# Expert matrices over 128 partitions, second products ahead of the next turn, one pair's matrices ahead of the scatter

**Profiler page.** One profiled execution on the slowest core, in us unless ns is written; L12 is line 12 of the kernel. 1 busy time (PEld: TensorE's weight loads), 2 busy tenths in 40 slices (PEclk: granted clock), 3 DMA queues, 4 the chain that ended last, 5 costly groups with the idle time before them and its releaser, 6 DMA issues.

```text
span 744.8 us, 10864 instructions
## 1 busy us (share of the span) xinstructions
PE 531.2 (71%) x3752; PEld 340.8 (46%) x3771; DVE 325.8 (44%) x1119; ACT 219.2 (29%) x776; POOL 124.6 (17%) x157
## 2 busy tenths in 40 slices
PE   1969897657628747787777968989799354675664
PEld 1646553435516532455445536969544111243332
DVE  5289789999981451221112145756453000000001
ACT  1355456675733201332332312525140000000000
POOL 0051744586740050000000220000000000000000
PEclk9977886756757958998899979999788787888889
DMA  8300000001000059999997139100000999999995
GB/s 195 113 1 1 0 1 0 2 0 35 0 0 2 4 162 303 314 291 274 282 293 251 36 102 416 43 1 0 0 1 26 427 423 425 417 408 412 412 412 212
DMA packets 39924, 124.65 MB, mean 167 GB/s; under 512 B 5724, under 2 KB 18552, under 8 KB 35784
## 3 DMA queue, kind: packets, MB, share of 16 engines
q1 hardware_dynamic: 38984, 122.54, 45.8%
q0 software_dynamic: 896, 1.58, 0.7%
HBM read 119.77 MB, written 4.33 MB: 167 GB/s over the span
## 4 chain that ended last, share of the span: by engine, by line
PE 38%; DMA 22%; DVE 20%; SPq 8%; issue 6%; ACT 5%; POOL 2%; DVEq 0%; ACTq 0%; POOLq 0%
PE bank L611 34%; DMA arena<-in_fc 15%; DMA OT<-expert_rows 4%; DVE arena L1476 3%; SPq L480 3%; DVE arena L1504 2%; SPq L525 2%; ACT arena L1145 2%; DVE arena L1508 2%; PE bank L980 2%; POOL expert_rows L598 1%; SPq L482 1%; DMA arena<-in_w2e 1%; DVE arena L1556 1%; SPq L476 1%
## 5 line engine op out<-in xcount | busy, mean ns | idle before, releaser
L611 PE MATMUL bank<-arena,OT 128*64 128x192 f32 (+2 forms) x640 | 84.7, 435 | 0.9 <-DVE OT L1698 0.5
L611 PE MATMUL bank<-arena,v 128*32 128x384 f32 x384 | 44.4, 630 | 34.8 <-DMA arena<-in_fc 34.8
L611 PE MATMUL bank<-cstb 128*128 128x512 bf16 (+1 forms) x228 | 61.6, 425 | 5.2 <-issue 3.0
L1284 ACT ACTIVATE OT<-bank,v 128x64 f32<-128x64 f32 x192 | 41.0, 345 | 82.0 <-PE bank L877 82.0
L611 PE MATMUL bank<-arena,L 128*32 128x192 f32 x768 | 43.4, 387 | 27.8 <-DMA arena<-in_fc 26.7
L611 PEld LDWEIGHTS bank<-arena,OT 128*64 128x64 f32 (+1 forms) x640 | 50.0, 152 | 22.5 <-issue 20.1
L611 PE MATMUL bank<-arena,qf 64*128 64x257 f32 (+1 forms) x144 | 40.1, 558 | 17.8 <-ACT qf L1099 9.6
L611 PEld LDWEIGHTS bank<-arena,L 128*32 128x32 f32 x768 | 27.2, 128 | 43.5 <-DMA arena<-in_fc 32.3
L611 PE MATMUL bank<-PT,v 128*64 128x128 f32 (+1 forms) x192 | 23.3, 385 | 29.3 <-ACT PT L1099 29.3
L611 PEld LDWEIGHTS bank<-arena,v 128*32 128x32 f32 x384 | 14.5, 138 | 64.5 <-DMA arena<-in_fc 39.0
L611 PEld LDWEIGHTS bank<-cstb 128*128 128x128 bf16 (+1 forms) x247 | 25.3, 108 | 38.8 <-issue 16.9
(11 more groups left out here) (335 smaller groups left out, 963.8 us busy)
## 6 DMA issues: line engine op xcount, KB each, us to landing
arena<-in_fc SPq DMA_DIRECT2D x32, 1152.0 KB, 12.0
arena<-in_fc SPq DMA_DIRECT2D x64, 576.0 KB, 12.0
arena<-in_w2e SPq DMA_DIRECT2D x31, 576.0 KB, 5.2
arena<-in_w1e SPq DMA_DIRECT2D x31, 384.0 KB, 4.5
arena<-in_w1e SPq DMA_DIRECT2D x62, 96.0 KB, 4.6
expert_rows<-hb SPq DMA_DIRECT2D x1, 1536.0 KB, 10.7
OT<-expert_rows SPq DMA_DIRECT2D x16, 96.0 KB, 5.8
expert_out<-neg SPq DMA_DIRECT2D x16, 96.0 KB, 3.5
```

Source lines behind the costliest of these rows:

```text
L611: return nc.tensor.matmul(o, l, r, start=start, stop=stop, **kw)
L1284: nc.scalar.activation(hT[p % 2][:, m, r], bank[:, 2 + 2 * (p % 2) + m // 3, at:at + R], ACT.Gelu, bias=b1t[:, m, 2 * p + g:2 * p + g + 1] ...
```

**Starting point.**

- time, median of 3 runs: 744.33 us
- the profiled execution's own time: 746.62 us
- its span in the profile: 744.8 us
- TensorE, VectorE, ScalarE, GpSimd busy: 71%, 44%, 29%, 17% of the span
- mean granted TensorE clock: 0.821 of full speed
- read from memory: 119.77 MB
- chain that ended last: TensorE 38%, DMA 22%, VectorE 20%, SyncE's issuing 8%

**Task.**

```python
D, E, TOP_K, D_FF = 192, 16, 2, 768
logits = einsum('bld,ed->ble', x, Wr)
probs = softmax(logits)
top_p, top_idx = top_k(probs, TOP_K)
gate_e = ...            # top_p spread over the 16 experts, zero elsewhere
def step(y, (W1e, b1e, W2e, b2e, ge)):
    h = gelu(einsum('bld,df->blf', x, W1e) + b1e)
    out = einsum('blf,fd->bld', h, W2e) + b2e
    return y + ge[..., None] * out
y = scan(step, zeros, experts)
return x + y
```

**Change tried.** The rows in `expert_rows` become 256 numbers wide: the first 128 of a token and then each of the other 64 twice in a row. GpSimd writes this copy (`xnd`) before the scatter. The lower 64 rows of the first matrix of an expert now lie over 128 partitions, each row cut into two halves on neighbouring partitions, by one transfer where there were two of 64 partitions. TensorE turns 128 + 128 columns instead of 128 + 64 + 64, and VectorE makes two masked copies of the second half with a vector that is 1 on even or on odd partitions. In the loop the second product of pair p is moved ahead of the turn of pair p+2, on TensorE and on VectorE. One pair's matrices instead of two are issued ahead of the wait for the scatter, and three instead of two behind the rows.

```diff
-    xs = nc.dram_tensor("expert_rows", (MT * R, D), F32).ap()
+    xs = nc.dram_tensor("expert_rows", (MT * R, 2 * P), F32).ap()
...
+        xnd = flat(L)[:, 0:TILES * 2 * P].rearrange("p (t n) -> p t n", t=TILES)
+        xgT = flat(OT0)[...].rearrange("p (k n) -> p k n", k=3)
+        parity = sb("parity", [P, 2])
...
             sp.dma_start(xs.rearrange("(t p) d -> p t d", p=P),
-                         hb[:, 0, :].unsqueeze(1).to_broadcast([P, MP, D])).then_inc(s_xz, 16)
+                         hb[:, 0:2, :]....to_broadcast([P, MP, 2 * P])).then_inc(s_xz, 16)
...
                 sp.dma_start(w1a[n], of(w1d[:, 0:P, :])).then_inc(s_ew[n // 2], 16)
-                for half in range(2):
-                    sp.dma_start(w1b[n][R * half:R * half + R, :],
-                                 of(w1d[:, P:D, half * (FF // 2):(half + 1) * (FF // 2)])).then_inc(s_ew[n // 2], 16)
+                sp.dma_start(w1b[n], w1d[ds(e, 1), P:D, :].rearrange("e p (a f) -> (e p a) f", a=2)).then_inc(s_ew[n // 2], 16)
...
             sp.wait_ge(s_eid, 1)
-            for p in range(2):
-                pair_weights(p)
+            pair_weights(0)
             sp.wait_ge(s_scat, 16 * TOPK * TILES)
             for p in range(NB):
                 tokens(p)
-            for p in range(2, NB):
+            for p in range(1, NB):
                 pair_weights(p)
...
-            pool.wait_ge(s_xz, 16)
+            pool.wait_ge(s_xn, 2 * TILES)
+            nc.gpsimd.tensor_copy(xnd[:, :, 0:P], xn[:, :, 0:P]).then_inc(s_xz, 1)
+            nc.gpsimd.tensor_copy(xnd[:, :, P:2 * P].rearrange("p t (n a) -> p t n a", a=2),
+                                  xn[:, :, P:D].unsqueeze(3).to_broadcast([P, TILES, R, 2])).then_inc(s_xz, 1)
+            pool.wait_ge(s_xz, 18)
             pool.wait_ge(s_pos, 1)
...
-                                                 xn[0:rows(t), t, :], None).then_inc(s_scat, 16)
+                                                 xnd[0:rows(t), t, :], None).then_inc(s_scat, 16)
...
                 nc.tensor.transpose(bank[:, 6, 0:P], xg[p % NB][:, 0:P], ident)
-                nc.tensor.transpose(bank[0:R, 6, P:2 * P], xg[p % NB][:, P:D], ident)
-                mm(bank[R:P, 6, P:2 * P], xg[p % NB][:, P:D], ident).then_inc(s_gxps, 1)
+                nc.tensor.transpose(bank[:, 6, P:2 * P], xg[p % NB][:, P:2 * P], ident).then_inc(s_gxps, 1)
...
-                for g in range(2):
-                    r = slice(R * g, R * g + R)
-                    for half in range(2):
-                        q = slice(R * half, R * half + R)
-                        i = mm(bank[r, half, 0:FF // 2], xgT[q, 1, r], w1b[n + g][q, :], False, True)
+                for half in range(2):
+                    for g in range(2):
+                        r = slice(R * g, R * g + R)
+                        i = mm(bank[r, half, 0:FF // 2], xgT[:, 1 + half, r], w1b[n + g], False, True)
...
                     fc1(p + 1)
+                fc2(p)
                 if p + 2 < MP:
                     turn_tokens(p + 2)
-                fc2(p)
...
-                nc.vector.tensor_copy(xgT, bank[:, 6, 0:2 * P].rearrange("p (k n) -> p k n", k=2)).then_inc(s_gx, 1)
+                nc.vector.tensor_copy(xgT[:, 0, :], bank[:, 6, 0:P])
+                for half in range(2):
+                    i = ts(xgT[:, 1 + half, :], bank[:, 6, P:2 * P], parity[:, half:half + 1], None, ALU.mult)
+                i.then_inc(s_gx, 1)
...
                     hidden_rows(p + 1)
+                expert_out(p)
                 if p + 2 < MP:
                     turn_tokens(p + 2)
-                expert_out(p)
```

More of the change, by code:

```diff
@@ L224, in vit_tower @@
         hT = [flat(OT0)[:, n * MF * P:(n + 1) * MF * P].rearrange("p (m n) -> p m n", m=MF) for n in range(2)]
-        xg = [flat(OT0)[:, 2 * MF * P + n * D:2 * MF * P + (n + 1) * D] for n in range(NB)]
-        xgT = flat(OT0)[:, 2 * MF * P + NB * D:2 * MF * P + NB * D + 2 * P].rearrange("p (k n) -> p k n", k=2)
+        xg = [flat(OT0)[:, 2 * MF * P + n * 2 * P:2 * MF * P + (n + 1) * 2 * P] for n in range(NB)]
+        xnd = flat(L)[:, 0:TILES * 2 * P].rearrange("p (t n) -> p t n", t=TILES)
+        xgT = flat(OT0)[:, 2 * MF * P + NB * 2 * P:2 * MF * P + NB * 2 * P + 3 * P].rearrange("p (k n) -> p k n", k=3)
+        parity = sb("parity", [P, 2])
         b1s = flat(v0)[0:E, 0:FF]
@@ L448, in _ @@
             sp.dma_start(xs.rearrange("(t p) d -> p t d", p=P),
-                         hb[:, 0, :].unsqueeze(1).to_broadcast([P, MP, D])).then_inc(s_xz, 16)
+                         hb[:, 0:2, :].rearrange("p a d -> p (a d)")[:, 0:2 * P].unsqueeze(1).to_broadcast([P, MP, 2 * P])).then_inc(s_xz, 16)
             def failures(t):
@@ L536, in _ @@
             nc.gpsimd.memset(h[:, TILES - 1, :], 0.0).then_inc(s_cleared, 1)
-            nc.gpsimd.memset(hb[:, 0, :], 0.0).then_inc(s_cleared, 1)
+            nc.gpsimd.memset(hb[:, 0:2, :], 0.0).then_inc(s_cleared, 1)
             nc.gpsimd.memset(am[:, :], 0.0).then_inc(s_cleared, 1)
@@ L849, in turn_tokens @@
                 last_odd = MT // 2 - 1
-                pe.wait_ge(s_ew[p % NB], 144 * (p // NB) + (80 if p == last_odd else 144))
+                pe.wait_ge(s_ew[p % NB], 112 * (p // NB) + (64 if p == last_odd else 112))
                 if p:
@@ L1599, in _ @@
             nc.vector.tensor_copy(onesb[:, :], const("ones"))
+            nc.vector.tensor_reduce(parity[:, :], ident.rearrange("p (n a) -> p a n", a=2), AX.X, ALU.add)
             link(tt(square[:, :], ident[0:E, 0:E], const("iota", E), ALU.mult))
```

**Outcome.** The edit saved 3.0% of the run time.

The changed kernel takes 721.7 us (median of 4 runs, 719.95 to 722.92) against 743.37 us of the kernel before beside it (4 runs): a ratio of 0.9695, with a 95% interval of 0.9639 to 0.9751. The profiled execution took 719.95 us, with a span of 718.2 us.

The account below looks back on a forecast made before the run. The prediction took the first expert layer's matrix stream as the bound: 34.5 MB after about 284 us at 322 GB/s take 107 us, so the last pair lands near 392 instead of 407, 15 us less; 730 us, range 714 to 743.

Parts of the forecast that it names:

- the gaps come from a loop: First expert layer: stores and next matrices wait behind pair p+2's rows, so hardly two pairs are in flight, 8 to 9 us each.
- perhaps somewhat more: First expert layer's stream: spreading over 128 partitions might lift the rate somewhat above 322 GB/s; no size given.
- the packets keep their sizes and the full rate is therefore 322 GB/s: First expert layer's matrix stream: unchanged packet sizes, so the full rate of 322 GB/s was expected, with no gap.
- 34.5 MB were left after 284 us: First expert layer: 34.5 MB remain after about 284 us with the wider rows, taking 107 us at 322 GB/s.
- the last pair would land near 392 us instead of 407: End of the expert stream: last pair lands near 392 instead of about 407 us, 15 us less.
- a pair's issuing gets shorter by 1.2 us, from 6.8: SyncE in the expert loop: one issue fewer per tile cuts its 6.8 us by about 1.2.
- rows start some 2 us earlier with less traffic in their way: Start of the layer, after the scatter: with only one pair's matrices ahead, rows may start some 2 us earlier.
- the masked copies are off the path: VectorE's masked copies were taken as off the path, changing little; no size given.
- The way in which it would have become slower: Packets, not gaps, hold the stream at 275 GB/s: last pair near 412, kernel 750 us; slower by over 1%: 0.08.

**Why the prediction was right in time and wrong in its main step.**

The prediction said 730 us, between 714 and 743; the change brought the kernel from 743.37 to 721.7 us. The direction and the range held, but for a reason that the prediction had as a side remark.

The main cause: the expert layer streams 36 MB of matrices, and in the old layout the lower 64 rows of each first matrix came by two transfers, one onto the lower and one onto the upper 64 partitions. In the old loop there were phases in which the DMA engines counted as busy but moved only 191 to 295 GB/s. With one transfer over all 128 partitions, and the new order, the stream runs at 400 GB/s. The new layout without the new order took 734.12 us (a ratio of 0.9801 to the kernel before), the new order without the new layout 743.44 us (0.9932).

With this one transfer split into lower and upper 64 partitions again, the otherwise unchanged new kernel ran at 315 GB/s and took 748.67 us, a ratio of 1.0014 to the kernel before: nothing of the gain was left, not even the 0.7% of the new order, as the rest of the new layout costs some 5 us itself (748.67 us against the 743.44 us of the new order alone). Part of that loss is SyncE's longer issuing: split into even and odd partitions, with just the same issues, the kernel took 733.58 us (0.9778) and ran at 366 GB/s in the loop, as fast as SyncE could issue, and at 400 GB/s early in the loop, where the kernel split into lower and upper ones moved 326.

By the length of the layer, from the last scatter issue to the first gather, in one profiled execution each (118.0 us with one transfer, 126.6 with even and odd, 141.0 with lower and upper partitions) 14 us belong to the place on the partitions and 9 us to the issuing. The medians of the whole kernel give 15 and 12 us, the ratios to the kernel before 2.4% and 0.8%. By each measure the place is the larger share; the ratios have intervals of 0.4 to 1.0% to either side, so that the smaller share is not clear of them. It is not the way in which memory is read: the even-and-odd kernel reads half rows as the old kernel did, and the lower-and-upper one reads whole rows, and the latter is the slow one.

The Trainium skill, SBUF — State Buffer, in "Door 1: The DMA port swizzle", states that the partitions 0 to 63 reach the 8 even of 16 ports into the memory and 64 to 127 the 8 odd ones, while by its formula all even partitions reach all 16; its section "Can I just issue two DMAs to hit both halves?" says that two transfers to the two halves serialize. The runs agree in kind: early in the loop 326 GB/s moved with lower and upper halves and 400 with even and odd ones, later 315 and 366. The traces do not show ports, so the ports themselves are the page's explanation and not shown here.

One thing stays open. Ahead of the loop, from 275.5 to 284 us, the kernel before moved 391 GB/s while it loaded its first matrices in the same way onto lower and upper halves. So such transfers do not slow the stream at all times, and no run shows what else it takes in the loop.

Point by point:

- That the gaps come from a loop, in which hardly two pairs are in flight, was the first step. The loop is real: the new order alone raised the busy share of the DMA engines from 0.91 to 1.04 (325 to 345 us). But it won only 0.7% (a ratio of 0.9932), because 305 to 314 GB/s moved at that share. The step that failed is to put the main gain there; that the rate would rise by spreading over 128 partitions stood in the prediction only as "perhaps somewhat more", and this was the main cause. With the new layout in place, though, the same order is worth 12 us (734.12 us without, 722.1 with it, both with two pairs ahead of the scatter).
- That the packets keep their sizes and the full rate is therefore 322 GB/s, perhaps somewhat more, was the term that was mis-sized. The 322 had been read as what the engines can do when fully busy. It was what they did in that loop with transfers onto lower and upper halves among the others; the same engines did 400 in the new loop, and 375 on average from 284 to 384 us.
- That 34.5 MB were left after 284 us was too small. At 375 GB/s, 37.5 MB moved from 284 to 384 us: 34.2 MB of matrices for 29 tiles, 2.1 of rows and 1.2 of stores. At the 322 GB/s of the prediction these take 116 us and end near 400 us, not 392. So bytes counted too low made up for a part of the rate taken too low, and that the time came out within 8 us is in part luck.
- That the last pair would land near 392 us instead of 407: the last rows were issued at 375.62, a transfer of rows takes 7.6 us to land in the median, and from 383 us on the stream stood still but for the last stores. This error of about 9 us is close to the 8 us between the predicted and the measured time.
- That a pair's issuing gets shorter by 1.2 us, from 6.8: it became 4.5 us, 2.3 us shorter. The two transfers of 64 partitions had taken about 1.13 us to issue and the one takes 0.34, and the issue of the second matrix got shorter too (0.38 us in most places, where it was 0.53), which had not been counted.
- That rows start some 2 us earlier with less traffic in their way: from the last scatter issue to the rows it took 1.9 us instead of 5.8. But it is not worth anything in the end: with two pairs ahead of the scatter the changed kernel took 722.1 us, the same.
- That the masked copies are off the path: TensorE waited for them 4.3 us in all, 0.24 us a pair in most of the loop, so they are not quite off it. With the old order and the same masks it waited 0.9 us.
- The way in which it would have become slower (packets hold the stream at 275 GB/s, whatever is in flight) did not occur, but it held half of the truth: with the old layout and no gaps the stream was held by its transfers, at 305 to 315 GB/s.

**What to carry to other kernels.**

A busy share of 1 on the DMA engines is not yet the stream's capacity: compare the GB/s at that share with another stage of the same kernel, and look at it in fine slices for phases that are busy and slow. Then ask which transfers land on the lower or the upper half of the partitions; even a sixth of the bytes coming that way held the stream of this loop at 315 instead of 400 GB/s. Two transfers onto every second partition did not hold it (400 GB/s where SyncE issued fast enough). Mend the layout first and the order after it: an order that keeps more in flight won 0.7% ahead of that and 12 us behind it.

**What was not expected of the hardware.**

- The busy share of the DMA engines was 1.04 both at 315 and at 400 GB/s. It cannot tell these apart.
- Transfers onto 64 partitions are not slow as such: with 64 even and 64 odd ones the stream reached 400 GB/s from 300 to 307 us, with 64 lower and 64 upper ones 326.
- The time to landing does not show which transfers are slow. The split ones took 8.1 us (median) with lower and upper halves and 4.4 with even and odd ones, but in the same two kernels the 384 KB over all 128 partitions took 7.6 and 4.3 us; and in the kernel before, the lower and upper halves landed in 4.6 us.
- In the kernel before, the same halves were in a stream of 391 GB/s from 275.5 to 284 us, ahead of the loop. Why they held the stream later and not there is not shown. The GB/s in 40 slices of half a microsecond from 268 to 288 us:

```profile
GB/s 0 187 9 123 68 307 415 264 144 89 166 218 393 369 258 375 403 397 427 427 369 375 393 409 372 421 363 384 396 377 383 371 237 264 276 313 313 283 226 214
```

- TensorE's granted clock was 1.00 of full speed (2.4 GHz) from 305 to 385 us of the changed kernel, and 0.78 to 0.95 in the same stretches before. TensorE was busy for 17.7 to 18.7 of 20 us in these stretches up to 365 us, and for 13.7 to 15.6 before. What this is worth in time was not tried.
